# Block-sparse attention and fp8 linear on one core: output seeds take their factor when they are written, and the opening of the tile pipeline is put in another order

### What does this kernel compute?

```
xn   = (x - mean(x)) / sqrt(var(x) + 1e-5)
A    = (w1 @ w2.T) * sparse_mask              # 1024 x 1024, non-zero only near the diagonal
y    = gelu(xn @ A.T + b2)                    # the attention branch
w_q  = fp8_e4m3(weight * w_scale)             # w_scale = 448 / max|weight|
x_q  = fp8_e5m2(xn * x_scale)                 # x_scale = 57344 / max|xn|, a maximum over all of xn
out  = x + y + (x_q @ w_q.T) / x_scale / w_scale + bias
```

### What was edited?

- `x_mul` is made by POOL alone: the clamp is put on the square, and one power of -0.5 gives the factor. DVE's clamp and reciprocal are gone from this place; DVE gets `x_inv` back later by a reciprocal of `x_mul`.
- Tile 0 is quantised by ACT (first half) and DVE (second half).
- The biases are no longer divided in place. `seed_y` takes `b2_mul` as the scale of its copy, and `seed_f` is a multiply by `f_inv` in place of a copy. Tile 3's bias seed moves from DVE to ACT (`seed_f3`).
- `add_bias` of tiles 0 and 1 comes last: POOL does it after `add_product`, and the store of these tiles waits for it.
- `quantiser(0)` is gone; nobody read it.
- The orders of ACT and DVE at the start of the pipeline change, and `keep_warm` ahead of the spread has 16 matmuls instead of 6.

```diff
-KEEP_WARM = (6, 8)
+KEEP_WARM = (16, 8)
...
             def store(q):
                 sp.wait_ge(out_ready, q + 1)
+                if q < 2:
+                    sp.wait_ge(bias_added, q + 1)
                 sp.dma_start(out_rows[q], x_all[:, SLOT[q], :]).then_inc(stored, 16)
...
             def add_bias(q):
 
-                pool.wait_ge(biases_loaded, 32)
-                wait_xs(pool, q)
+                pool.wait_ge(out_ready, q + 1)
                 nc.gpsimd.tensor_tensor(x_all[:, SLOT[q], :], x_all[:, SLOT[q], :], bias_bc, ALU.add)\
                     .then_inc(bias_added, 1)
...
             pool.wait_ge(x_sqmax, 1)
-            nc.gpsimd.tensor_tensor(x_am, x_sq, plus_half[:, :], ALU.pow).then_inc(x_amax, 1)
+            nc.gpsimd.tensor_scalar(x_cl, x_sq, (XSCALE * AMAX_EPS) ** 2, 1.0 / E5M2_MAX ** 2, ALU.max, ALU.mult)\
+                .then_inc(x_clamped, 1)
+            pool.wait_ge(x_clamped, 1)
+            nc.gpsimd.tensor_tensor(x_mul, x_cl, minus_half[:, 0:1], ALU.pow).then_inc(x_scale, 1)
             pool.wait_ge(x_scale, 1)
-            quantiser(0)
             quantiser(1)
-            add_bias(0)
-            add_bias(1)
-            pool.wait_ge(f_scale, 1)
-            pool.wait_ge(bias_added, 2)
-            nc.gpsimd.tensor_scalar(bias_bc, bias_bc, f_inv, None, ALU.mult).then_inc(bias_scaled, 1)
...
                 if q == 0:
                     act.wait_ge(x_scale, 1)
                     act.wait_ge(x0_transposed, 1)
-                else:
-                    act.wait_ge(xT_ready, q)
-                act.activation(quantised(q), psF[:, :] if q == 0 else xT, ACT.Copy, scale=x_mul,
-                               saturate=False).then_inc(xq_first, 1)
+                    act.activation(quantised(0)[:, 0:HALF], psF[:, 0:HALF], ACT.Copy, scale=x_mul,
+                                   saturate=False).then_inc(xq_first, 1)
+                    return
+                act.wait_ge(xT_ready, q)
+                act.activation(quantised(q), xT, ACT.Copy, scale=x_mul, saturate=False).then_inc(xq_first, 1)
...
                 act.wait_ge(u_ready, q - 1)
-                act.wait_ge(b2_scaled, 1)
-                act.activation(ps_y[q % 2][:, :], b2_bc, ACT.Copy).then_inc(y_seeded, 1)
+                act.wait_ge(y_scale, 2)
+                act.activation(ps_y[q % 2][:, :], b2_bc, ACT.Copy, scale=b2_mul).then_inc(y_seeded, 1)
+
+            def seed_f3():
+                act.wait_ge(f_scale, 1)
+                act.wait_ge(out_ready, 2)
+                act.activation(ps_f[1][:, :], bias_bc, ACT.Copy, scale=f_inv).then_inc(f3_seeded, 1)
...
-                dve.wait_ge(bias_scaled, 1)
+                dve.wait_ge(f_scale, 1)
                 dve.wait_ge(out_ready, q - 1)
-                nc.vector.tensor_copy(ps_f[q % 2][:, :], bias_bc).then_inc(f_seeded, 1)
+                nc.vector.tensor_scalar(ps_f[q % 2][:, :], bias_bc, f_inv, None, ALU.mult).then_inc(f_seeded, 1)
...
-            dve.wait_ge(x_amax, 1)
-            then(nc.vector.tensor_scalar(x_inv, x_am, XSCALE * AMAX_EPS, 1.0 / E5M2_MAX, ALU.max, ALU.mult))
-            nc.vector.reciprocal(x_mul, x_inv).then_inc(x_scale, 1)
-            sum_parts(1)
             dve.wait_ge(biases_loaded, 32)
             add_b2(0)
+            dve.wait_ge(x_scale, 1)
+            nc.vector.tensor_scalar(quantised(0)[:, HALF:D], psF[:, HALF:D], x_mul, None, ALU.mult,
+                                    saturate=False).then_inc(xq0_half, 1)
+            sum_parts(1)
+            add_b2(1)
+            then(nc.vector.reciprocal(x_inv, x_mul))
             nc.vector.tensor_scalar(f_mul, x_inv, inv_ws, 1.0 / XSCALE, ALU.mult, ALU.mult)
             nc.vector.tensor_scalar(y_mul, a_inv, x_inv, 1.0 / XSCALE, ALU.mult, ALU.mult).then_inc(y_scale, 1)
-            dve.wait_ge(x_scale, 1)
             nc.vector.tensor_scalar(f_inv, x_mul, ws, XSCALE, ALU.mult, ALU.mult).then_inc(f_scale, 1)
-            then(nc.vector.tensor_scalar(b2_mul, a_mul, x_mul, XSCALE, ALU.mult, ALU.mult))
-            add_b2(1)
+            nc.vector.tensor_scalar(b2_mul, a_mul, x_mul, XSCALE, ALU.mult, ALU.mult).then_inc(y_scale, 1)
             add_gelu(0)
+            sum_parts(2)
             add_gelu(1)
             dve.wait_ge(f_done, 1)
             add_product(0)
-            sum_parts(2)
+            sum_parts(3)
             seed_f(2)
             dve.wait_ge(f_done, 2)
             add_product(1)
-            seed_f(3)
-            sum_parts(3)
+            add_b2(2)
+            add_b2(3)
             for a in range(2, NT, 2):
                 b = a + 1
-                if a < FIRST:
-                    add_b2(a)
-                    add_b2(b)
-                    dve.wait_ge(t1_ready, FIRST)
-                    nc.vector.tensor_scalar(b2_bc, b2_bc, b2_mul, None, ALU.mult).then_inc(b2_scaled, 1)
                 add_gelu(a)
                 add_gelu(b)
```

More of the change, by code:

```diff
@@ L183, in sparse_linear_plus_fp8_linear @@
         sc = sb("sc", [P, 24], F32)
-        (w_pm, w_am, inv_ws, ws, a_pm, a_am, a_inv, a_mul, y_mul, x_pm, x_am, x_sq, x_inv, x_mul,
+        (w_pm, w_am, inv_ws, ws, a_pm, a_am, a_inv, a_mul, y_mul, x_pm, x_cl, x_sq, x_inv, x_mul,
          f_mul, off_cnt, off_any, y_mul_first, b2_mul, f_inv) = [sc[:, i:i + 1] for i in range(20)]
@@ L252, in sparse_linear_plus_fp8_linear @@
         x_sqmax = sem("x_sqmax")
-        x_amax = sem("x_amax")
+        x_clamped = sem("x_clamped")
         x_scale = sem("x_scale")
@@ L267, in sparse_linear_plus_fp8_linear @@
         f_scale = sem("f_scale")
-        b2_scaled = sem("b2_scaled")
-        bias_scaled = sem("bias_scaled")
         y_seeded = sem("y_seeded")
         f_seeded = sem("f_seeded")
+        f3_seeded = sem("f3_seeded")
+        xq0_half = sem("xq0_half")
         hlT_loaded = [sem(f"hlT_loaded{i}") for i in range(HLT_RING)]
@@ L332, in wait_range, with wait_quantiser @@
             eng.wait_ge(signal, next(i for i, (lo, hi) in enumerate(RANGES) if q < hi) + 1)
+        def wait_quantiser(eng, q):
+            eng.wait_ge(quant_ready, next(i for i, (lo, hi) in enumerate(RANGES) if q < hi))
         def wait_xs(eng, q):
@@ L519, in _ @@
                     .then_inc(const_ready, 1)
-            pool.wait_ge(const_ready, 5)
+            pool.wait_ge(const_ready, 4)
             def round_weight(j):
@@ L614, in _ @@
                 for q in (a, a + 1):
+                    if q < 2:
+                        add_bias(q)
                     if q + AHEAD < NT:
@@ L736, in normalise @@
             def normalise(q):
-                wait_range(act, quant_ready, q)
+                wait_quantiser(act, q)
                 act.wait_ge(xl_ready, q - 1)
@@ L769, in seed_y @@
                 act.wait_ge(u_ready, q - 1)
-                act.wait_ge(b2_scaled, 1)
-                act.activation(ps_y[q % 2][:, :], b2_bc, ACT.Copy).then_inc(y_seeded, 1)
+                act.wait_ge(y_scale, 2)
+                act.activation(ps_y[q % 2][:, :], b2_bc, ACT.Copy, scale=b2_mul).then_inc(y_seeded, 1)
[3 more added lines that the diff above has]
+                act.activation(ps_f[1][:, :], bias_bc, ACT.Copy, scale=f_inv).then_inc(f3_seeded, 1)
             quantise(0)
+            gelu(0)
             quantise(1)
-            gelu(0)
             gelu(1)
@@ L782, in _ @@
             quantise(3)
-            for a in PAIRS:
-                if a > 0:
+            normalise(6)
+            seed_f3()
+            gelu(2)
+            gelu(3)
+            seed_y(4)
+            seed_y(5)
+            high(6)
+            normalise(7)
+            high(7)
+            for a in range(2, NT, 2):
+                if a > 2:
                     gelu(a)
@@ L790, in _ @@
                 for q in (a + 2, a + 3):
-                    if FIRST <= q < NT:
+                    if 5 < q < NT:
                         seed_y(q)
@@ L988, in add_gelu @@
                 dve.wait_ge(gelu_ready, q + 1)
-                if q < 2:
-                    dve.wait_ge(bias_added, q + 1)
-                else:
-                    wait_xs(dve, q)
+                wait_xs(dve, q)
                 nc.vector.tensor_tensor(x_q, ps_y[q % 2][:, :], x_q, ALU.add).then_inc(u_ready, 1)
@@ L1084, in _ @@
                         .then_inc(g_attn_masked, 1)
-                dve.wait_ge(g_bias_loaded, 32)
                 with dve.Fori(0, NT) as t:
@@ L1103, in _ @@
         def _(pe):
-            pe.wait_ge(const_ready, 5)
+            pe.wait_ge(const_ready, 4)
             def row_sums(i):
@@ L1205, in ffn @@
                 wait_xq(pe, q)
-                if q >= 2:
-                    pe.wait_ge(f_seeded, q - 1)
+                if q == 3:
+                    pe.wait_ge(f3_seeded, 1)
+                elif q >= 2:
+                    pe.wait_ge(f_seeded, max(1, q - 2))
                 for h in range(2):
                     for k in range(KB):
+                        if q == 0 and h == 0 and k == KB // 2:
+                            pe.wait_ge(xq0_half, 1)
```

6 lines of the change are left out of this document (removed).

### Where does the old version spend its time?

The page is one execution under the profiler, slowest core; times in us unless marked ns, Lnnn a source line. Parts: engine busy times, 40 slices in busy tenths (PEclk is TensorE's granted clock), DMA queues, the critical chain, the costliest instruction groups (busy, mean ns, idle before and its releaser), DMA issues.

```text
span 287.4 us, 6791 instructions
## 1 busy us (share of the span) xinstructions
PE 236.0 (82%) x2745; PEld 163.0 (57%) x2745; DVE 218.4 (76%) x236; ACT 202.0 (70%) x242; POOL 193.1 (67%) x120
## 2 busy tenths in 40 slices
PE   0059799980446997369999999999999999999994
PEld 0049688870344363165756756747747657567561
DVE  3989989999997789576785785786877766766753
ACT  1099969999998555959678687696696696852320
POOL 2000699999995793899986997966967868754000
PEclk9999999996559799959999999999999999999998
DMA  7999999999998609889899899796796697785113
GB/s 284 418 411 410 407 409 408 409 382 409 329 238 144 189 2 138 230 205 221 221 241 209 242 207 216 229 232 149 218 196 165 188 166 212 182 190 180 73 78 146
DMA packets 83936, 68.84 MB, mean 240 GB/s; under 512 B 69696, under 2 KB 71488, under 8 KB 83904
## 3 DMA queue, kind: packets, MB, share of 16 engines
q1 hardware_dynamic: 83904, 68.40, 82.0%
HBM read 34.83 MB, written 16.78 MB: 180 GB/s over the span
## 4 chain that ended last, share of the span: by engine, by line
PE 60%; DVE 3%; ACT 2%; issue 2%; DMA 1%; POOL 1%; ACTq 0%; POOLq 0%; DVEq 0%
PE psT L1210 19%; PE psF L1210 18%; PE psY L1195 12%; PE psZ L1195 11%; DMA home<-home 1%; DVE maxsq L868 1%; PE psT L1228 1%; DVE wq_nat L1013 1%; POOL home L553 1%; ACT squares L645 0%; ACT home L739 0%; ACT junk L632 0%; ACT psZ L771 0%; DVE x_all L998 0%; ACT wqT L660 0%
## 5 line engine op out<-in xcount | busy, mean ns | idle before, releaser
L584 POOL TENSOR_TENSOR wq_nat<-home 128x1024 fp8e5<-128x1024 f16 x28 | 59.5, 2126 | 4.3 <-DMA home<-home 3.3
L553 POOL TENSOR_TENSOR home<-home 128x1024 f16<-128x1024 f32 x22 | 47.4, 2155 | 19.3 <-ACT home L745 18.8
L1210 PE MATMUL psF<-wqT,wq_nat 128*128 128x512 f16 x256 | 57.9, 379 | 1.6 <-ACT wq_nat L754 1.6
L1210 PE MATMUL psT<-wqT,wq_nat 128*128 128x512 f16 x256 | 58.2, 380 | 0.0
L1195 PE MATMUL psY<-split,home 64*128 64x200 f16 (+4 forms) x960 | 40.2, 233 | 11.8 <-ACT psZ L771 6.8
L765 ACT ACTIVATE psY<-psY,sc 128x1024 f32<-128x1024 f32 x14 | 15.2, 1088 | 46.8 <-PE psY L1195 46.8
L1195 PEld LDWEIGHTS psY<-split,home 64*128 64x128 f16 x960 | 37.3, 97 | 18.4 <-issue 18.4
L1210 PEld LDWEIGHTS psF<-wqT,wq_nat 128*128 128x128 fp8e5 x256 | 24.9, 98 | 32.1 <-ACT wq_nat L754 2.1
L993 DVE TENSOR_TENSOR x_all<-psY,x_all 128x1024 f32<-128x1024 f32 x16 | 19.6, 1224 | 30.4 <-ACT psY L765 26.6
L868 DVE TENSOR_REDUCE maxsq<-squares 128x1 f32<-128x1024 f32 x32 | 38.1, 1213 | 2.6 <-ACT squares L645 2.5
L1195 PE MATMUL psZ<-split,home 64*128 64x200 f16 (+4 forms) x960 | 40.0, 232 | 0.0
(11 more groups left out here) (112 smaller groups left out, 362.5 us busy)
## 6 DMA issues: line engine op xcount, KB each, us to landing
x_all<-in_L_attn_x_dram SPq DMA_DIRECT2D x32, 512.0 KB, 14.5
out_dram<-x_all SPq DMA_DIRECT2D x31, 512.0 KB, 3.3
x_all<-in_L_attn_w_dram SPq DMA_DIRECT2D x16, 512.0 KB, 15.4
x_all<-in_L_ffn_weight_dram SPq DMA_DIRECT2D x8, 512.0 KB, 6.4
squares<-_L_attn_sparse_mask_dram SPq DMA_DIRECT2D x2, 414.0 KB, 4.1
biases<-_L_attn_sparse_mask_dram SPq DMA_DIRECT2D x6, 132.0 KB, 10.7
squares<-_L_attn_sparse_mask_dram SPq DMA_DIRECT2D x2, 350.0 KB, 3.3
squares<-_L_attn_sparse_mask_dram SPq DMA_DIRECT2D x2, 286.0 KB, 3.2
```

The costliest lines, as they stand in the source:

```text
L553: nc.gpsimd.tensor_tensor(hl[q % HL_RING][:, D:2 * D], xs[:, q % 2, :], hl[q % HL_RING][:, 0:D], ALU.subtract).then_inc(xl_ready, 1)
L584: nc.gpsimd.tensor_tensor(quantised(q % XQ_RING), hlT[:, q % HLT_RING, 0:D], hlT[:, q % HLT_RING, D:2 * D], ALU.add, saturate=False)\
L1210: ins = nc.tensor.matmul(ps_f[q % 2][:, HALF * h:HALF * h + HALF], quantised(q % XQ_RING)[:, P * k:P * k + P], wqT[:, k, HALF * h:HALF * h ...
```

### How long did it take before?

| what | value |
|---|---|
| median of 3 runs | 290.67 us (289.71 to 291.77) |
| the profiled execution | 289.15 us |
| its span (first to last instruction) | 287.4 us |
| TensorE busy | 236.0 us, 82% of the span |
| VectorE, ScalarE, GpSimd busy | 218.4, 202.0 and 193.1 us |
| mean granted TensorE clock | 0.943 of full |

### What was predicted before the run?

PE alone bounds it from attention(6) at 137.49, 11.22 us a pair; only that start can move. 4.04 us earlier less 1.96 for the clock is 2.08: 290.67 - 2.08 = 288.6, range 287.7 to 289.5 (8 in 10: 286.2 to 291.0).

### Did it help?

Faster: a run takes 0.75% less time than it did.

| | before | changed |
|---|---|---|
| median (range), 7 runs each | 290.74 us (289.71 to 291.77) | 288.68 us (287.81 to 288.91) |
| ratio, 95% interval | | 0.9925 [0.9902, 0.9949] |
| profiled execution, its span | 289.15, 287.4 us | 288.41, 286.5 us |

The changed kernel is 2.06 us faster, 0.75%. In a later session, beside experiments, it took 289.16 us in 12 runs against 290.14 in 23, a ratio of 0.9977 [0.9959, 0.9995]: 0.98 us. The two intervals do not meet. So there is a gain, of about 1 to 2 us, and its size is not firmer than that.

What follows compares the result with a forecast made beforehand.

Steps and rivals of the forecast that it cites:

- DVE's opening: DVE's first operations from 94.50, without the wait for add_bias: sum_parts(3) done at 105.25, add_gelu(3) at 112.4.
- The seed with its scale: On ACT, a seed that carries a scale takes 1.09 us in place of 1.02; four on the path, 0.3 in all.
- attention(4): On PE, the pair 4, 5 starts behind ffn(3) at about 114.4, 10 us ahead of 124.36; most is given back.
- POOL and SP: add_bias(1) and tile 1's store hold tile 6's transposes, landing at 126.0; via ACT, seeds for attention(6) end at 133.45.
- The clock: PE idles 5.0 us before attention(6), which then starts at half clock and gives 1.96 us back.
- The clock stays up: Rival, PE before attention(6): full clock is kept or the hole is shorter, all 4.04 us gained, 286.6; chance 0.31.
- The store makes it slower: Rival, SP's queue: tile 6's transposes land 8.4 us after issue behind the store, 292.3; turns at about 6.8; chance 0.10.
- Sixteen matmuls delay the spread: Rival, PE's keep-warm: at half clock they end at 96.2, the spread comes 2.4 late, 291.0; chance 0.06.
- Nothing moves: Rival, PE: another, unseen wait holds attention(6) at 137.5, time stays 290.7; chance 0.06.

Runs made afterwards that it cites:

- stores_later: Changed kernel with the stores of tiles 0 and 1 issued only with tiles 24 and 26; 285.90 us, ratio to before 0.9842.
- bias_late: Changed kernel with add_bias of tiles 0 and 1 moved on POOL to the seventh pair, their stores moved likewise on SP; 283.89 us, ratio to before 0.9792.
- zeros_in_ffn5: Changed kernel with 16 more matmuls of zeros at the end of ffn(5), result unchanged; 287.32 us, ratio to before 0.9896.
- stores_behind: Changed kernel with the stores of tiles 0 and 1 issued on SP behind the transposes of tiles 6 and 7; 290.10 us, ratio to before 0.9990.
- changed_again: The changed kernel, unaltered, measured a second time in a later session; 289.16 us, ratio to before 0.9977.

### Why was the prediction right, step by step?

**The time** was right (288.6 forecast, 288.68 measured), with the mechanism that I gave the best chance. That is in part luck. The same steps forecast 287.07 us for the profiled execution, and it took 288.41: the profiled executions lie 0.74 us apart, not 2.08. Of these 1.34 us, attention(8) accounts for 0.83 (147.39 for 148.64 - 2.08 = 146.56), and 0.51 lie behind the last matmul and outside the span. The step to the median was off by as much the other way: I kept before's 1.5 us between profiled execution and median, and the changed kernel had 0.27. Before's profiled execution (289.15) lay below all its seven runs, the changed kernel's did not. The second measurement, a gain of 0.98 us, is nearer to what the profiles show than the forecast is.

**DVE's opening** was right almost to the row. Its last parts:

```profile
95.69 0.74 DVE L1041 TENSOR_SCALAR wq_nat<-psF,sc 128x512 fp8e5<-128x512 f32 x1
...
103.94 1.39 DVE L1025 TENSOR_TENSOR wq_nat<-home 128x1024 f32<-128x1024 f16 x1
105.25 1.28 DVE L1017 TENSOR_SCALAR psT<-biases,sc 128x1024 f32<-128x1024 f32 x1
...
111.29 1.21 DVE L1005 TENSOR_TENSOR x_all<-psZ,x_all 128x1024 f32<-128x1024 f32 x1
```

`sum_parts(3)` takes 1.39 us where it was 3.12, and ends at the forecast 105.25; add_gelu(3) ends at 112.50 for 112.4. Single terms were off: half of tile 0 took 0.74 (0.65 to the next start) for 0.6, the new `seed_f` 1.28 for 1.22. The fastest row, 0.75, is thus no measure for a tensor_scalar into PSUM. By this the trace agrees with what the prediction drew from the Trainium skill (VectorE: DVE Perf Modes, Why PSUM operands drop a tier).

**The seed with its scale**: 1.10 to 1.12 us, forecast 1.09 from the two gelus in the earlier trace rows. ACT's copy without one took 1.02. The Trainium skill (ScalarE: Activation LUTs, What ACT_TABLE_LOAD costs) puts some 93 ns on a scale or bias that is handed over as one value per partition; the difference here, 0.08 to 0.10 us, agrees.

**attention(4)**: 114.66 for 114.4. The sum as it was written (96.1, three times 3.49, and 4.24) gives only 110.8; four ffn stand ahead of attention(4), and four times 3.49 give the 114.3 that was used and that the trace bears out (96.45 + 18.21). That nearly ten microseconds would come and be given back was right, and so was where.

**POOL and SP** was the step with the largest error: attention(6) at 134.55 for 133.45. Four terms of it were too small: `low(6)` began 0.16 late, `add_bias(1)` took 2.34 where I had counted 2.1 (its high end in the earlier trace rows was right), the transposes were issued 0.58 behind it for 0.45, and `high(9)` started 5.25 behind their issue (they landed after 5.2) for 4.7. Together that is 1.08. ACT's steps behind them were 0.13 shorter than forecast, and 0.15 more is the step from the end of the last seed (134.40) to PE, which I had put at nothing although shows 0.14 (124.22 to 124.36). The chain itself (add_bias, store, transpose, `high(9)`, `gelu(4)`) stood in the trace as written, and stores_later with bias_late shows that, with `add_bias` before it, it is worth 5.0 us by D.

**The clock**: that it would fall and cost about 2 us was right (1.66 by zeros_in_ffn5, forecast 1.96). How it fell was not foreseen. I had the wait ahead of ffn(5) too (about 2.9 us, up to 125.05), but no fall in it, and one fall in a hole of 5.0 us. The holes were 2.83 and 4.00 us, with two falls, the second of them inside attention(6); the first made ffn(5) longer, which hid part of the wait and cost nothing.

**The rivals.** "The clock stays up" did not come by itself, but made by hand it gave 287.3, where I had put 286.6. "The store makes it slower" did not come in the changed kernel. A landing above its 6.8 us came one pair later in stores_behind (8.9), but stores_later has it (8.6) without these two stores, so they are not its cause. (The landing of 8.4 us in the earlier trace rows is that of a transpose at 72.1, in the first part.) "Sixteen matmuls delay the spread" is refuted: they end at 93.0 and the spread starts at 93.92. (By the rival's own numbers, 0.245 and 0.436 us each, it would have decided from the fourth slow one on, not from the sixth.) "Nothing moves" is refuted by the trace, though by time alone changed_again is close to it.

### What carries over to other kernels?

When a queue in hand-written order is made faster at its head, list what every other queue has to do from that moment to the next pair, because the work that was put off (here the bias additions, two stores and the roundings of the next tiles) sits exactly there. Work without a deadline, such as the store and the last addition of the first tiles, belongs where the queues have slack, not at the first place at which its input is ready: moving it, and three instructions of ACT, gave about four times what the change gave, or more. And count a hole on TensorE with what its clock will cost behind it, here 1.5 to 1.7 us for a hole of 4. A better order on ACT alone gave 0.7 to 1.7 us; with DVE's new opening and the late biases beside it the same order gave some 8 us more.
